# Class product inside the low part of h, sums beside twins and counts, a single signal for each twin, another bank for group 0's picked rows

**Profiler page.** One profiled execution on the slowest core, in us unless ns is written; L12 is line 12 of the kernel. 1 busy time (PEld: TensorE's weight loads), 2 busy tenths in 40 slices (PEclk: granted clock), 3 DMA queues, 4 the chain that ended last, 5 costly groups with the idle time before them and its releaser, 6 DMA issues.

```text
span 512.3 us, 7347 instructions
## 1 busy us (share of the span) xinstructions
PE 490.2 (96%) x2440; PEld 335.5 (65%) x2440; DVE 361.9 (71%) x859; ACT 338.8 (66%) x699; POOL 373.4 (73%) x343
## 2 busy tenths in 40 slices
PE   1997999899999999999999999999999999999996
PEld 0264667567776677767776677767777677776774
DVE  5998797978776977778776977778776764522334
ACT  4745988547778577767778577776778655555551
POOL 0255648946788877787888777787887788778773
PEclk9999899999999999999999999999999999999998
DMA  8992284446655365665646465665544243444424
GB/s 309 354 375 84 84 324 170 170 166 232 258 205 233 152 256 209 232 218 216 246 175 265 163 243 208 232 248 187 180 189 148 84 163 138 166 164 165 165 82 164
DMA packets 27717, 102.74 MB, mean 201 GB/s; under 512 B 2080, under 2 KB 2592, under 8 KB 27680
## 3 DMA queue, kind: packets, MB, share of 16 engines
q1 hardware_dynamic: 27296, 101.23, 52.5%
q0 software_dynamic: 384, 1.05, 0.6%
HBM read 68.72 MB, written 33.55 MB: 200 GB/s over the span
## 4 chain that ended last, share of the span: by engine, by line
PE 89%; DVE 4%; DMA 2%; ACT 2%; POOL 1%; issue 1%; SPq 0%; DVEq 0%; POOLq 0%; ACTq 0%
PE ps L591 47%; PE ps L597 24%; PE ps L621 5%; PE aux L557 5%; PE aux L652 4%; DMA xin<-x 2%; PE aux L544 1%; PE aux L580 1%; DVE onehot L809 1%; PE aux L660 1%; PE ps L628 1%; PE aux L567 1%; DVE res L903 1%; ACT hb L321 1%; ACT r L357 0%
## 5 line engine op out<-in xcount | busy, mean ns | idle before, releaser
L458 POOL TENSOR_TENSOR r_lo<-r,r_hi 128x512 fp32r<-128x512 f32 x128 | 168.2, 1336 | 86.7 <-ACT r_hi L380 84.7
L447 POOL TENSOR_TENSOR h_lo<-hb,h_hi 128x512 fp32r<-128x512 f32 x128 | 167.2, 1329 | 7.0 <-ACT h_hi L343 6.9
L903 DVE SCALAR_TENSOR_TENSOR res<-ps,bias,res 128x512 f32<-128x512 f32 x128 | 90.2, 746 | 71.3 <-PE ps L628 71.2
L321 ACT ACTIVATE hb<-xin,nmean,rstd 128x1024 f32<-128x1024 f32 x64 | 79.0, 1236 | 48.7 <-DVE nmean L747 48.7
L591 PE MATMUL ps<-r_hi,w_hi 128*128 128x512 f32 x256 | 108.9, 425 | 1.2 <-ACT r_hi L372 1.2
L591 PE MATMUL ps<-h_hi,w_hi 128*128 128x512 f32 x256 | 102.4, 400 | 2.2 <-DVE res L903 2.2
L591 PE MATMUL ps<-r_hi,w_lo 128*128 128x512 f32 x256 | 102.2, 399 | 0.0
L591 PE MATMUL ps<-h_hi,w_lo 128*128 128x512 f32 x256 | 102.0, 399 | 0.0
L363 ACT ACTIVATE r<-ps,beta 128x512 f32<-128x512 f32 x64 | 43.5, 684 | 63.8 <-PE ps L621 63.8
L726 DVE BATCH_NORM_STATS2 stats<-xin 128x6 f32<-128x512 f32 x128 | 79.1, 676 | 4.2 <-DMA xin<-x 4.1
L597 PE MATMUL ps<-h_lo,w_hi 128*128 128x512 f32 x256 | 73.6, 409 | 0.0
(11 more groups left out here) (91 smaller groups left out, 548.3 us busy)
## 6 DMA issues: line engine op xcount, KB each, us to landing
res<-x SPq DMA_DIRECT2D x32, 1024.0 KB, 4.9
out<-res SPq DMA_DIRECT2D x31, 1024.0 KB, 4.0
xin<-x SPq DMA_DIRECT2D x30, 1024.0 KB, 7.2
xin<-x SPq DMA_DIRECT2D x4, 512.0 KB, 5.4
out<-res SPq DMA_DIRECT2D x4, 256.0 KB, 2.1
w<-w_t SPq DMA_DIRECT2D x1, 256.0 KB, 9.8
cst<-small SPq DMA_DIRECT2D x1, 229.0 KB, 7.5
xg<-x_t,rows POOLq DMA_INDIRECT x8, 5.4
```

The source lines that it names most:

```text
L321: last = nc.scalar.activation(hb[:, a, kf], xin[:, b % NX, kf], ACT.Relu, bias=nmean[:, kf, e:e + 1], scale=rstd[:, kf, e:e + 1], accum_ou ...
L447: last = nc.gpsimd.tensor_tensor(h_lo[:, kf, n], hb[:, b % NH, kf, n], h_hi[:, kf, n].bitcast(F32), ALU.subtract)
L458: last = nc.gpsimd.tensor_tensor(r_lo[:, kf, n], r[:, kf, n], r_hi[:, kf, n].bitcast(F32), ALU.subtract)
L903: nc.vector.scalar_tensor_tensor(res[:, b % NR, m, n], bank[m][:], bias2[:, m:m + 1], res[:, b % NR, m, n], ALU.add, ALU.add).then_inc(out ...
```

**Old kernel.**

- time, median of 3 runs: 513.33 us (512.64 to 514.0)
- the profiled execution: 514.12 us, span 512.3 us
- busy share: PE 96%, POOL 73%, DVE 71%, ACT 66%
- mean granted TensorE clock: 0.987
- from memory and to it: 68.72 MB read, 33.55 MB written

**Reference program.**

```python
h = jnp.maximum(_layernorm(x, axis=-1), 0.0)          # over the 1024 nodes
A = _construct_adj(h, 8)       # per batch: outer product of the mean feature vector, top 9 of each row less the first,
                               # symmetric, ones on the diagonal: a 0/1 matrix of 1024 by 1024
xr = jnp.swapaxes(h, 1, 2)
h1 = jax.nn.relu(_gc(xr, A, adj, b1))                 # _gc: (A / degree) @ (x @ W.T + b)
h2 = _gc(h1, A, adj, b2)
return x + jnp.swapaxes(h2, 1, 2)
```

**Modification.**

- POOL: `tables` moves ahead of `split_r(t+1, 0)`. In steps 2 to 29 `products(t+1)` goes between the two instructions of `split_h(t+2, 0)`, with its waits.
- DVE: `group_counts` and `group_twin` get an accumulator output (`beside`) that nobody reads. The code of node 0 in `codes` takes its operand from PSUM (`ZERO`), which a new instruction in `top_first` writes.
- Each twin signals by itself, and `masks` waits for the one that its batch needs. The second twin of group 0 moves from ahead of the biases to behind `spreads(8, 0)`.
- PE, start-up: seven filler calls follow `layer1(0, 1)` directly, then counts, then transposes; `layer1(1, 0)` comes behind them, and the second filler block goes.
- The picked rows of group 0 are transposed into columns 256 to 511 of `aux`.

```diff
--- before.py
+++ after.py
@@ -135,6 +135,7 @@
         rows = sb("rows", [P, 1], U32)
         xg = sb("xg", [P, S])
         cnt = sb("cnt", [P, 1])
+        beside = sb("beside", [P, 2])
         cnt_d = sb("cnt_d", [P, G * NCLS])
         mix = sb("mix", [P, 2, G, NCLS, NSRC])
         rdeg = sb("rdeg", [P, 2, G, NCLS])
@@ -151,6 +152,7 @@
         aux = pb("aux", [P, 2 * H])
         V2 = aux[:, 0:P]
         XT = aux[:, H:H + S].rearrange("p (k q e) -> p k q e", k=KF, q=G)
+        XT0 = aux[:, H - S:H].rearrange("p (k q e) -> p k q e", k=KF, q=G)
         X1 = aux[:, H + S:H + S + KF * G * NCLS].rearrange("p (m g c) -> p m g c", m=KF, g=G)
         at = H + S + KF * G * NCLS
         DEG = aux[:, at:at + G * NCLS].rearrange("p (g c) -> p g c", g=G)
@@ -158,6 +160,7 @@
         SUMS = aux[:, at + 40:at + 40 + KF * G * 3].rearrange("p (k s g) -> p k s g", k=KF, s=3)
         PICK = aux[:, at + 64:at + 64 + K_TOP]
         STAT = aux[:, at + 72:at + 72 + K_TOP]
+        ZERO = aux[:, at + 80:at + 81]
         NBC = aux[:, 2 * H - G * NCLS:2 * H]
 
         def c_(name):
@@ -440,10 +443,23 @@
 
         @block.gpsimd
         def _(pool):
-            def split_h(b, h):
+            def products(b):
+                e, gp, g = b % RB, (b // G) % 2, b % G
+                shape = [P, KF, NCLS, NSRC]
+                pool.wait_ge(mix_ready, b // G + 1)
+                pool.wait_ge(r_ready, 2 * nth(b, 1))
+                if b > 0:
+                    pool.wait_ge(src3_ready, b)
+                nc.gpsimd.tensor_tensor(
+                    prod[:], src2[:, :, e].unsqueeze(2).broadcast_to(shape),
+                    mix[:, gp, g].unsqueeze(1).broadcast_to(shape), ALU.mult).then_inc(prod_ready, 1)
+
+            def split_h(b, h, between=None):
                 n = half_of(h)
                 pool.wait_ge(hhi_ready, nth(b, h))
                 for kf in range(KF):
+                    if kf == 1 and between is not None:
+                        products(between)
                     last = nc.gpsimd.tensor_tensor(h_lo[:, kf, n], hb[:, b % NH, kf, n], h_hi[:, kf, n].bitcast(F32),
                                                    ALU.subtract)
                 last.then_inc(hlo_ready, 1)
@@ -502,29 +518,20 @@
             tables(0)
             split_h(1, 1)
 
-            def products(b):
-                e, gp, g = b % RB, (b // G) % 2, b % G
-                shape = [P, KF, NCLS, NSRC]
-                pool.wait_ge(mix_ready, b // G + 1)
-                pool.wait_ge(r_ready, 2 * nth(b, 1))
-                if b > 0:
-                    pool.wait_ge(src3_ready, b)
-                nc.gpsimd.tensor_tensor(
-                    prod[:], src2[:, :, e].unsqueeze(2).broadcast_to(shape),
-                    mix[:, gp, g].unsqueeze(1).broadcast_to(shape), ALU.mult).then_inc(prod_ready, 1)
-
             for t in range(-1, LAST):
+                if t > 0 and (t + 1) % G == 0:
+                    tables((t + 1) // G)
                 if t == 1:
                     gather(1)
                 split_r(t + 1, 0)
-                if t == 1:
-                    products(2)
-                if t >= 0 and t + 2 < NB:
-                    split_h(t + 2, 0)
-                if t > 0 and (t + 1) % G == 0:
-                    tables((t + 1) // G)
-                if t != 1:
+                if 1 < t < LAST - 1:
+                    split_h(t + 2, 0, t + 1)
+                else:
+                    if t == 0:
+                        split_h(2, 0)
                     products(t + 1)
+                    if t == 1:
+                        split_h(3, 0)
                 split_r(t + 1, 1)
                 if t >= 0 and t + 2 < NB:
                     split_h(t + 2, 1)
@@ -563,8 +570,9 @@
                 pe.wait_ge(gathered, 16 * (k + 1))
                 pe.wait_ge(code_ready, 3 * k + 3)
                 pe.wait_ge(fv_copied, 3 * k + 3)
+                a = H if k > 0 else H - S
                 for kf in range(KF):
-                    last = nc.tensor.matmul(aux[:, H + kf * P:H + kf * P + P], xg[:, kf * P:kf * P + P], c_("ident"),
+                    last = nc.tensor.matmul(aux[:, a + kf * P:a + kf * P + P], xg[:, kf * P:kf * P + P], c_("ident"),
                                             start=True, stop=True, skip_group_check=True)
                 last.then_inc(xt_done, 1)
 
@@ -615,7 +623,7 @@
 
 
             def masks(b, h):
-                pe.wait_ge(onehot_ready, b // G + 1)
+                pe.wait_ge(onehot_ready, 2 * (b // G) + 1 + b % G // 2)
                 for m in range(KF):
                     q = rows_of(b, m)
                     nc.tensor.matmul(pair1(b, h)[m][:], mask[q, :], onehot_of(b, m, half_of(h)), start=False, stop=True,
@@ -670,12 +678,11 @@
             pe.wait_ge(w_loaded, 16)
             layer1(0, 0)
             layer1(0, 1)
+            pe.wait_ge(fv_copied, 3)
+            idle_products(7, H)
+            spread_counts(0)
+            transposes(0)
             layer1(1, 0)
-            pe.wait_ge(fv_copied, 3)
-            idle_products(6, H)
-            transposes(0)
-            spread_counts(0)
-            idle_products(4, H)
             class_values(0)
             pe.wait_ge(mask_ready, 1)
             masks(0, 0)
@@ -752,7 +759,8 @@
                 nc.vector.memset(fv[:, N:], PAST)
                 dve.wait_ge(fv_copied, 3 * k + 3)
                 nc.vector.max(best[:], fv[:, 0:N]).then_inc(dve_top, 1)
-                nc.vector.tensor_scalar(STAT, fv[:, 1:K_TOP + 1], 0.0, 6.0, ALU.is_equal, ALU.add).then_inc(static_ready, 1)
+                nc.vector.tensor_scalar(STAT, fv[:, 1:K_TOP + 1], 0.0, 6.0, ALU.is_equal, ALU.add)
+                nc.vector.tensor_scalar(ZERO, fv[:, 0:1], 0.0, 4.0, ALU.is_equal, ALU.add).then_inc(static_ready, 1)
                 nc.vector.tensor_scalar(code[:], fv[:, 0:N], 0.0, 4.0, ALU.is_equal, ALU.add).then_inc(zero_ready, 1)
 
             def top_next(k):
@@ -791,7 +799,7 @@
                                                ALU.min, ALU.add).then_inc(code_ready, 1)
                 nc.vector.scalar_tensor_tensor(code_r[:, 0:K_TOP], fv[:, 1:K_TOP + 1], 0.0, STAT, ALU.min,
                                                ALU.add).then_inc(code_ready, 1)
-                nc.vector.scalar_tensor_tensor(code_r[:, N - 1:N], fv[:, 0:1], 0.0, code[:, 0:1], ALU.min,
+                nc.vector.scalar_tensor_tensor(code_r[:, N - 1:N], fv[:, 0:1], 0.0, ZERO, ALU.min,
                                                ALU.add).then_inc(code_ready, 1)
 
             def group_onehot(k):
@@ -801,14 +809,14 @@
 
             def group_counts(k):
                 dve.wait_ge(counted, k + 1)
-                nc.vector.tensor_scalar(cnt_d[:], c_("pick_n"), cnt[:], None, ALU.mult).then_inc(cntd_ready, 1)
+                nc.vector.tensor_scalar(cnt_d[:], c_("pick_n"), cnt[:], None, ALU.mult, ALU.add,
+                                        accum_out=beside[:, 0:1]).then_inc(cntd_ready, 1)
 
             def group_twin(k, i):
                 q = slice(64 * i, 64 * i + 64)
                 o = slice(64 - 64 * i, 128 - 64 * i)
-                last = nc.vector.tensor_scalar(onehot[o, k % 2, 1], code_r[q], c_("cls")[q], None, ALU.is_equal)
-                if i == 1:
-                    last.then_inc(onehot_ready, 1)
+                nc.vector.tensor_scalar(onehot[o, k % 2, 1], code_r[q], c_("cls")[q], None, ALU.is_equal, ALU.add,
+                                        accum_out=beside[o, 1:2]).then_inc(onehot_ready, 1)
 
             def group_degrees(k):
                 gp = k % 2
@@ -840,7 +848,7 @@
             def group_gathered(k):
                 e = slice(G * (k % 2), G * (k % 2) + G)
                 shape = [P, KF, G, 16]
-                hg = XT[:, :, :, 0:16]
+                hg = XT[:, :, :, 0:16] if k > 0 else XT0[:, :, :, 0:16]
                 dve.wait_ge(xt_done, k + 1)
                 nc.vector.tensor_tensor(hg, hg, rstd[:, :, e].unsqueeze(3).broadcast_to(shape),
                                         ALU.mult).then_inc(dve_gnorm, 1)
@@ -929,7 +937,6 @@
             group_gathered(0)
             group_sources(0)
             group_twin(0, 0)
-            group_twin(0, 1)
             group_biases(0)
             moments(6)
             spreads(7, 0)
@@ -938,6 +945,7 @@
             class_terms(0)
             join(7)
             spreads(8, 0)
+            group_twin(0, 1)
 
 
             table(0)
```

**After the run.** The edit saved 1.3% of the run time.

The changed kernel takes **506.05 us** (median of 4 runs, 505.91 to 507.4); four runs of the kernel before on the same chip gave 513.59 (512.64 to 514.0). The ratio on record is 0.9866, with an interval of 0.985 to 0.9883 (the two medians alone would give 0.9853). 507.0 was forecast, within 505.0 to 510.4: 1.0 us too high, and inside the range.

A forecast was written before the change was run, and what follows sets the result against it. PE was taken to bound the kernel, busy 336.00 of 336.00 us from 114 to 450, so only its waits or lower clock could give gains. 2.8 + 3.3 + 0.6 = 6.7 us gave 507.0, range 505.0 to 510.4.

The forecast's parts named there:

- Start-up: Up to ACT's first relu: earlier counts and one twin ahead of the biases bring the relu 2.8 us earlier.
- The cover for the second twin: Start-up, DVE: the second twin's 1.35 us fits in DVE's 1.68 us wait, unless PE runs at the upper level.
- Group 1: PE's wait for DVE falls by 1.76 us and the clock stays up, worth 1.5: 3.3 us together.
- The bound in which the counts stay at 1.15: Group 1 on DVE: the counts save nothing, instead of the 0.84 us taken.
- Last group: Near the end, POOL's earlier tables remove PE's 0.60 us wait: 0.6 us.
- Steady state: The 28 iterations with the product inside h's low part: costed at nothing, PE's queue being the cover.
- The feared opposite: Steady state: h_lo, with the product in its middle, costs PE in every iteration past 1.6 us of lateness.
- The clock in the new gap: Rival, start-up: the clock halves after PE's wait from 37.1 to 38.0; gain 0.3 instead of 2.8, 509.5 us; chance 0.12.
- Full price of the sums: Rival, DVE: twins not held up become 0.6 us longer each, 508.2 us; chance 0.07.
- Group 1 gaining nothing: Rival: POOL holds up another DVE instruction, PE waits as long and loses its clock, 510.3 us; chance 0.07.
- Pieces that don't bite: Rival: DVE waits for layer1(1,0) what it saved, group 1's wait stays; within 0.3% of before, 513 us; chance 0.05.
- slower: Rival, steady state: POOL's wait for r inside h_lo makes layer 1's low products late, 521 us; chance 0.06.

The follow-up runs named there:

- b_start: The kernel before with the whole start-up part alone (filler, order, bank, second twin behind spreads(8, 0)): 512.23 us, ratio 0.9973.
- a_plain_twins: The changed kernel with twins without sums (sums beside the counts alone): 507.41 us, ratio 0.9879.
- b_prod: The kernel before with only POOL's class product moved between the two instructions of h's low part, in steps without tables: 509.31 us, ratio 0.9933.
- b_code: The kernel before with only the last code's operand taken from PSUM: 512.53 us, ratio 0.999.
- b_tables: The kernel before with only POOL's tables moved ahead of the low part of r: 512.07 us, ratio 0.9981.
- b_pool: The kernel before with POOL's new order alone (tables first, product inside the low part of h): 508.65 us, ratio 0.9912.
- b_sums: The kernel before with only the sums beside counts and twins: 510.7 us, ratio 0.9957.
- b_sums_code: The kernel before with sums beside counts and twins and the last code's operand from PSUM: 509.5 us, ratio 0.9937.
- a_old_start: The changed kernel with the start-up of before: 508.3 us, ratio 0.9909.
- a_keep_sums: The changed kernel with three filler products before the class values, layer1(1,0) and second twin later, group 1 column sums one product later: 508.17 us, ratio 0.9908.

**Why the prediction was right, point by point.**

- **Start-up, 2.8 forecast, 2.93 in the trace.** Every link came 0.7 to 0.9 us ahead of its worked-out time (degrees 37.72 against 38.45, biases 42.44 against 43.3), 0.59 of it by the input's earlier landing; from one to the next the steps are as worked out. What was left out is what comes after the relu. That term was taken to reach the end whole; the medians give 2.2. The cover for the second twin held as stated, and so did its condition: where PE runs at the upper level the cover goes and PE stands 3.1 us for the table (`b_start`, `a_plain_twins`), though the table itself is no later there (53.1 and 53.0) than in the changed kernel (53.1). What the forecast did not have is that the clock then falls behind this wait.
- **Group 1, 3.3 forecast, 3.30 measured.** The wait fell by 1.94 (1.76 forecast), the clock's part is the other 1.36 (1.5). The 1.94 are 1.03 of the code, 0.90 of the counts and 0.01 of the twins. The bound in which the counts stay at 1.15 is out, and twins with sums are 2.60 against 2.70, because the reading of a sum starts before its instruction has ended on record (90.31, with 89.10 + 1.27 = 90.37). That the terms are a sum is true only because both edits are in: the code alone gave 0.4, as what held it up went on to the twins. And POOL's new order, which I cost at nothing there, would have freed 1.0 us of the wait by itself.
- **The price of sums.** It depends on what runs beside. Where POOL waits or makes only its short product, plain twins take 0.75 and 0.88 (`b_prod`), and sums would cost 1.0 us for both; in the changed kernel, where code and counts end sooner, plain twins meet POOL's h_lo again and take 2.88 against 2.60 (`a_plain_twins`). The Trainium skill's VectorE: DVE Perf Modes gives the first in its section on the perf-mode tier table: the plain form may run at several elements a cycle from SBUF. The trace agrees where nothing holds the twins (0.75 us, against 1.27 with a sum). The Trainium skill also has it that a VectorE instruction in a two-port mode and a GpSimd one lock each other out for a whole instruction (SBUF — State Buffer, on its two separate sides). The 3.41 and 2.98 us side by side in `b_code` agree, and the twin with a sum, never off 1272 to 1279 ns, behaves as an instruction that needs no such lock. No run looks at the lock itself.
- **Last group, 0.6 forecast, 0.68 measured**, and `b_tables` shows it alone.
- **Steady state, 0 forecast, 1.13 measured: the step that failed.** It read 336.00 busy of 336.00 us as proof that work moved elsewhere "can give nothing back". The lag of 0.2 us between two short products lies under the 0.50 us on record for `masks` and does not show as idle. The lag was to be seen in the timeline: `masks` at 135.49 and `add_terms` at 135.70, one pair in each of groups 1 to 5; all other pairs are 0.01 to 0.04 apart. The feared opposite, h_lo late by the product in its middle, did not come: no half-iteration is longer than before by as much as 0.02 us.
- **Rivals.** The clock in the new gap: did not fall at 0.85 us (1.00 in 38 to 43), falls at 3.43. Full price of the sums: not at group 1. Group 1 gaining nothing: nearly so in `b_code` alone (0.43 us). Pieces that don't bite, and slower: no sign.
- **The total.** That it came within 1.0 us is in part luck: the 1.1 us of the steady state were not forecast, and the start-up's term was 0.6 too large by the medians; the two stand against each other.

Why the start-up's 2.93 us shrink to 2.2 in the medians: the kept profiles point at the execution of the kernel before that was profiled. Eight profiled kernels, their edits elsewhere aside, have PE's start-up of before (before, `b_pool`, `b_prod`, `b_tables`, `b_code`, `b_sums`, `b_sums_code`, `a_old_start`). From MAX8 to layer 2 of (3,0) they take 66.1 to 67.4 us, 66.9 on average, and in them the clock falls anywhere from 45.2 to 48.8 us. The one of before is the longest (67.4); the changed kernel takes 64.6. Against the average the start-up gains 2.3. Left open: where the clock falls from run to run and why, and how far the changed kernel's own start-up varies, of which there is one profile. Runs of before spread over 3 us (510.8 to 514.3).

**What to carry to other kernels.**

A full busy line is no proof of a full engine: compare the start times of instructions that should start together. When two engines hold each other up, taking one held instruction out sends the hold on to the next, so such savings must be counted for the whole run of instructions up to the one that somebody waits for. An earlier start is worth what the next wait leaves of it; look for that wait before adding terms.

**What the runs showed of the hardware that was not expected.**

- An accumulator beside a `tensor_scalar` gives it a fixed duration beside POOL's work: 1272 to 1279 ns in 16 of 16 twins, 236 to 246 in 8 of 8 counts; 746 to 1849 and 230 to 1153 without. Reading it takes 0.08 us, most of it inside that duration (90.31 against an end at 90.37).
- Holding is mutual and moves: in `b_code` POOL's h_lo takes 2.98 us at group 1 instead of 2.5. Its product beside the twins takes 0.92 there, as in the kernel before (0.93), where the other 31 take 0.47 to 0.50.
- The length of a wait alone does not settle the clock. It was still at 1.00 behind waits of PE of 0.29, 0.85, 1.26, 1.29 and 2.06 us (the last in `a_keep_sums`, at 71.02), and at the lower level behind waits of 1.79 (`b_code`), 2.23, 3.09 and 3.43. At group 1 it fell in all four profiles with a wait of 1.79 or more and in none of the ten with 1.29 or less. It also fell at about 45 us in the changed kernel, behind the class values, masks and a short filler, with no wait of over 1 us in front.
